# A two-layer gated cross-attention kernel: keys and values projected ahead of the queries, two query projections laid among the first maxima, routing sums and gathers placed elsewhere

**Profiler page.** One profiled execution on the slowest core, in us unless ns is written; L12 is line 12 of the kernel. 1 busy time (PEld: TensorE's weight loads), 2 busy tenths in 40 slices (PEclk: granted clock), 3 DMA queues, 4 the chain that ended last, 5 costly groups with the idle time before them and its releaser, 6 DMA issues.

```text
span 994.1 us, 13572 instructions
## 1 busy us (share of the span) xinstructions
PE 878.8 (88%) x4064; PEld 433.4 (44%) x4065; DVE 653.5 (66%) x1260; ACT 479.7 (48%) x625; POOL 168.6 (17%) x269
## 2 busy tenths in 40 slices
PE   4989999999983999999987779999999969995088
PEld 2542333333351666666654413333333554442077
DVE  5988888888450222222259887888888368688942
ACT  1232777777751111112122216777777666497750
POOL 3330111111118000000028212200001704000000
PEclk9895999999996999999999758999999999998589
DMA  7494746665435010111057891343430000000001
GB/s 230 133 282 81 203 118 161 166 170 145 129 106 175 22 32 32 37 33 35 27 166 229 193 225 39 80 88 82 83 80 8 1 1 0 1 0 0 0 33 53
DMA packets 71259, 91.44 MB, mean 92 GB/s; under 512 B 25894, under 2 KB 56870, under 8 KB 71206
## 3 DMA queue, kind: packets, MB, share of 16 engines
q1 hardware_dynamic: 62844, 67.38, 27.2%
q0 software_dynamic: 5584, 19.93, 6.2%
q10 hardware_dynamic: 2784, 3.54, 1.1%
HBM read 62.99 MB, written 27.44 MB: 91 GB/s over the span
## 4 chain that ended last, share of the span: by engine, by line
PE 77%; DVE 12%; issue 3%; DMA 3%; ACT 2%; POOL 1%; SPq 0%; DVEq 0%; POOLq 0%; ACTq 0%
PE PS L1433 12%; PE PS L1465 12%; PE PS L1454 11%; PE PS L1637 8%; PE PS L1615 8%; PE PS L1704 7%; PE PS L1722 4%; PE PS L1408 3%; PE PS L1571 3%; DVE MX L1078 2%; PE PS L1626 2%; DMA X<-in_x 2%; PE PS L1479 1%; DVE cmx L1344 1%; DMA BIG<-MR 1%
## 5 line engine op out<-in xcount | busy, mean ns | idle before, releaser
L1078 DVE TENSOR_REDUCE MX<-PS 128x1 f32<-128x512 f32 x512 | 320.1, 683 | 43.8 <-PE PS L1433 42.2
L780 ACT ACTIVATE Pt<-PS 128x1024 f32<-128x1024 f32 x256 | 248.6, 1021 | 113.7 <-PE PS L1454 113.7
L1433 PE MATMUL PS<-KSt,BIG 96*128 96x512 bf16 x512 | 189.3, 416 | 9.2 <-DVE PS L1101 5.3
L1454 PE MATMUL PS<-BIG,KSt 99*128 99x512 bf16 x512 | 153.5, 386 | 1.1 <-DMA BIG<-MR 1.1
L1465 PE MATMUL PS<-Pt,VS 128*17 128x512 f32 x1024 | 136.4, 598 | 0.0
L1433 PEld LDWEIGHTS PS<-KSt,BIG 96*128 96x128 bf16 x512 | 41.0, 99 | 163.9 <-DVE MX L1078 108.0
L1170 DVE COPY Pt<-PS 128x512 f32<-128x512 f32 x46 | 29.7, 686 | 87.0 <-PE PS L1626 87.0
L1637 PE MATMUL PS<-BIG,Pt 128*128 x368 | 84.2, 382 | 1.1 <-DVE Pt L1170 1.0
L1615 PE MATMUL PS<-BIG,KSt 128*128 x184 | 84.1, 600 | 0.6 <-DVE KSt L1175 0.4
L1704 PE MATMUL PS<-KSt,BIG 128*128 128x512 f32 x192 | 83.2, 593 | 1.6 <-DVE KSt L1267 0.9
L1454 PEld LDWEIGHTS PS<-BIG,KSt 99*128 99x128 bf16 x512 | 50.4, 99 | 56.2 <-issue 3.6
(11 more groups left out here) (169 smaller groups left out, 1000.8 us busy)
## 6 DMA issues: line engine op xcount, KB each, us to landing
qk_parts<-BIG SPq DMA_DIRECT2D x64, 192.0 KB
BIG<-in_w POOLq DMA_DIRECT2D x12, 1024.0 KB, 5.9
BIG<-qk_parts SPq DMA_DIRECT2D x32, 192.0 KB, 3.3
KSt<-qk_parts SPq DMA_DIRECT2D x32, 192.0 KB, 3.8
v_rows<-BIG SPq DMA_DIRECT2D x8, 544.0 KB
VS<-v_rows SPq DMA_DIRECT2D x32, 136.0 KB, 2.9
BIG<-qk_parts SPq DMA_DIRECT2D x32, 128.0 KB, 3.9
KSt<-qk_parts SPq DMA_DIRECT2D x32, 128.0 KB, 4.0
```

The source lines that it names most:

```text
L780: act.activation(PP[:, 2 * (kc % 2) + half, :, :].rearrange("p h t -> p (h t)"), ST[half], ACT.Exp, scale=DK ** -0.5).then_inc(exp_done, 1)
L1078: dve.tensor_reduce(MX[:, g % 2, i % TB, i // TB:i // TB + 1], ring(i), AX.X, ALU.max, negate=True).then_inc(max_taken, 1)
L1433: pe.matmul(ring(i), QS[0:ROWS, g, h, qc * P:(qc + 1) * P], KS[0:ROWS, g, h, :], start=True, stop=True).then_inc(max_done, 1)
L1454: last = pe.matmul(ST[half][:, i * S:(i + 1) * S], KS[0:ROWS + PARTS, g, h, kc * P:(kc + 1) * P], QS[0:ROWS + PARTS, g, h, :], start=True, ...
```

**Old kernel.**

| | before |
|---|---|
| median of 3 runs | 996.72 us (995.42 to 997.26) |
| the profiled execution | 995.76 us |
| its span | 994.1 us |
| TensorE busy | 878.8 us (88%) |
| VectorE busy | 653.5 us (66%) |
| ScalarE busy | 479.7 us |
| GpSimd busy | 168.6 us |
| granted TensorE clock, mean | 0.931 |

**Computes.**

```python
x = x + tanh(g_xattn[0]) * L0_xattn(layernorm(x), ctx, ctx, W_q, W_k, W_v, W_o)
x = x + tanh(g_ffn[0])   * L0_ffn(layernorm(x), scores, expert_weights, expert_indices, w1, w2, bias)
x = x + tanh(g_xattn[1]) * L1_xattn(layernorm(x), ctx, ctx, Wq, bq, Wk, bk, Wv, bv, Wo, bo)
x = x + tanh(g_ffn[1])   * L1_ffn(layernorm(x), w_gate, w_up, w_down)

def xattn(q_in, k_in, v_in, ...):
    q, k, v = split_heads(q_in @ Wq + bq), split_heads(k_in @ Wk + bk), split_heads(v_in @ Wv + bv)
    scores = einsum('bhqd,bhkd->bhqk', q, k) / sqrt(16)
    out = einsum('bhqk,bhkd->bhqd', softmax(scores), v)
    return merge_heads(out) @ Wo + bo

def L0_ffn(x, ...):                      # xf: tokens x 256
    order = argsort(flat_idx); tok = order // 2
    h = gelu(ragged_dot(xf[tok], w1, tokens_per_expert))
    ys = ragged_dot(h, w2, tokens_per_expert) * flat_w[order][:, None]
    return zeros_like(xf).at[tok].add(ys) + bias
```

**Patch.** The keys and the values of each batch are projected ahead of its queries, in the order k0 v0 k1 v1 q0 k2 v2 q1 k3 v3 (numbers in the order of the layer), and the queries q2 and q3 stand between the first 22 maxima. The second bfloat16 part moves from VectorE to ScalarE. The first norm is in two halves, and x turns into the queries' operand as before. The weights are loaded one by one, keys' first. In layer 1 the key and value weights and the first context are loaded during the experts into spare places, the norm of the batches that take no expert result runs during the last three expert tiles, and the gathers stand two at a time between the parts; the sums for the batches 0 and 1 take two instructions a tile in place of three, and those of batch 1 and its norm stand among the maxima. The routing sums of layer 0 move into the last batch of attention. The rows of ones are written to a tile of their own, stored, and loaded into the stack.

```diff
-        BV = BIG[:, at:at + D]; at += D
-        BQK = BIG[:, at:at + 4]; at += 4
-        TGBO = BIG[:, at:at + D]; at += D
         assert at <= E * KC * FF
...
+        k32 = KSt[:, :].bitcast(F32)
+        CT_NEXT = k32[:, 2048:3072].rearrange("p (c t) -> p c t", c=KC)
+        AW_NEXT = k32[:, 3072:4096].rearrange("p (c n) -> p c n", c=2 * KC)
         XN = Pt[:, :].rearrange("p (i n) -> p i n", i=NT)
+        XN_REST = [OT[:, :, :].rearrange("p q t -> p (q t)").rearrange("p (i n) -> p i n", i=TB),
+                   VS[:, :, :, :, :].rearrange("p g t h d -> p (g t h d)")[:, 0:TB * D].rearrange("p (i n) -> p i n", i=TB)]
         XF = BIG[:, 3 * QC * D:3 * QC * D + NT * D].rearrange("p (i n) -> p i n", i=NT)
...
+        MADE = {("k", 0): 0, ("k", 1): 1, ("q", 0): 2, ("k", 2): 3, ("q", 1): 4, ("k", 3): 5, ("q", 2): 6, ("q", 3): 7}
+        def made(layer, kind, p, c):
+            return KC * (2 * B * layer + MADE[kind, p]) + c
...
+        def qk_bank(kind, p, c):
+            return bank((4 if kind == "q" and p < 2 else 2) + c)
+        def context(layer, p):
+            b = ORDER[layer][p]
+            return CT_NEXT if layer and p == 0 else CT[:, :, b * S:(b + 1) * S]
...
+        def weight(layer, which):
+            return AW_NEXT[:, (which - 1) * KC:which * KC, :] if layer and which else AW[:, which * KC:(which + 1) * KC, :]
...
+        def normed(layer, p):
+            return XN_REST[p] if layer and p < 2 else XN[:, TB * ORDER[layer][p]:TB * ORDER[layer][p] + TB, :]
...
-        NORMS = [("first", range(NT)), ("moe", range(ROUTED)), ("rest", range(ROUTED, NT)), ("back0", range(TB)),
+        NORMS = [("first0", range(2 * TB)), ("first1", range(2 * TB, NT)), ("moe", range(ROUTED)), ("rest", range(ROUTED, NT)), ("back0", range(TB)),
...
+                store_parts(layer, "k", 0)
+                store_values(layer, 0)
+                if layer == 0:
+                    sp.wait_ge(ones_kept, 16)
+                    load_ones()
+                store_parts(layer, "k", 1)
+                store_values(layer, 1)
+                store_parts(layer, "q", 0)
+                store_parts(layer, "k", 2)
+                for j in range(4):
+                    sp.wait_ge(part_out[j], 32 * (n0 + 1))
+                load_stack(layer, 0, 0)
+                store_values(layer, 2)
+                load_stack(layer, 0, 1)
+                store_parts(layer, "q", 1)
+                sp.wait_ge(v_out, 16 * (n0 + 1))
+                if layer:
+                    sp.wait_ge(tr_done, KC * (n0 + 2))
+                load_v(layer, 0, 0)
+                load_v(layer, 0, 1)
+                store_parts(layer, "k", 3)
+                store_values(layer, 3)
+                if layer:
+                    load_ones()
+                load_stack(layer, 0, 2)
+                load_v(layer, 0, 2)
+                store_parts(layer, "q", 2)
+                load_stack(layer, 0, 3)
+                load_v(layer, 0, 3)
+                store_parts(layer, "q", 3)
                 if layer:
                     load_quantised()
...
             sp.wait_ge(scattered, 16 * TOPK * ROUTED)
             load_slots(0, 0, 0)
             load_slots(0, 1, 1)
+            load_biases(sp, 1)
+            sp.dma_start(TGBO[:, :], io["attn_bvo"][1, 1].partition_broadcast(P)).then_inc(ab_in, 16)
...
-                    load_layer(sp, 1)
+                    load_context(sp, 1, 1)
+                    load_weight(sp, 1, 0, awq_in)
+                    load_context(sp, 1, 2)
+                    load_context(sp, 1, 3)
                 store_results(t // 2, t % 2)
...
-                            gather(TB * (n - B) + j)
-            prep(0)
+                low_part(layer, "k", 0)
+                if layer:
+                    gp.wait_ge(ys_out[0], 16 * ((SLOT_TILES + 1) // 2))
+                    gp.wait_ge(ys_out[1], 16 * (SLOT_TILES // 2))
+                    gather(0)
+                    gather(1)
+                low_part(layer, "k", 1)
+                if layer:
+                    gather(2)
+                    gather(3)
+                low_part(layer, "q", 0)
+                low_part(layer, "k", 2)
+                if layer:
+                    gather(4)
+                    gather(5)
+                low_part(layer, "q", 1)
+                if layer:
+                    gather(6)
+                low_part(layer, "k", 3)
+                if layer:
+                    gather(7)
+                low_part(layer, "q", 2)
+                split_max(B * layer, 0)
+                low_part(layer, "q", 3)
...
+            def high_parts(layer, kind, p):
+                for c in range(KC):
+                    act.wait_ge(qk_done, made(layer, kind, p, c) + 1)
+                    wait(act, part_out[slot(kind, c)], 32 * (B * layer + p))
+                    act.activation(part_of(slot(kind, c), 0), qk_bank(kind, p, c), ACT.Identity,
+                                   bias=bias_of(kind, c)).then_inc(hi_done, 1)
+                for c in range(KC):
+                    act.wait_ge(r_done, made(layer, kind, p, c) + 1)
+                    act.activation(part_of(slot(kind, c), 1), RB[:, c, :], ACT.Copy).then_inc(mid_done, 1)
...
+            def rest_of(layer, kind, p, c):
+                at = made(layer, kind, p, c)
+                dve.wait_ge(hi_done, at + 1)
+                wait(dve, lo_done, at - 1)
+                dve.scalar_tensor_tensor(RB[:, c, :], qk_bank(kind, p, c), bias_of(kind, c), part_of(slot(kind, c), 0),
+                                         ALU.add, ALU.subtract).then_inc(r_done, 1)
...
+            def prep_first():
+                rests(0, "k", 0)
+                norm_var("first0")
+                route_ranks()
+                take_values(0, 0)
+                norm_writes("first0", 0, 0, NORM_TILES["first0"])
+                rests(0, "k", 1)
+                take_values(0, 1)
+                link(dve, norm_stats(NORM_TILES["first1"], "first1"))
+                norm_var("first1")
+                rests(0, "q", 0)
+                rests(0, "k", 2)
+                take_values(0, 2)
+                norm_writes("first1", 0, 2, NORM_TILES["first1"])
+                rests(0, "q", 1)
+                rests(0, "k", 3)
+                take_values(0, 3)
+                dve.wait_ge(v_taken, 8)
+                dve.memset(PV, 0.0).then_inc(pv_zero, 1)
+                maxima(0, 0, range(6))
+                rest_of(0, "q", 2, 0)
+                maxima(0, 0, range(6, 10))
+                rest_of(0, "q", 2, 1)
+                maxima(0, 0, range(10, 16))
...
+            def prep_second():
+                rests(1, "k", 0)
+                take_values(1, 0)
+                rests(1, "k", 1)
+                take_values(1, 1)
+                rests(1, "q", 0)
+                rests(1, "k", 2)
+                take_values(1, 2)
+                combine(0)
+                combine(1)
+                rests(1, "q", 1)
+                combine(2)
+                combine(3)
+                dve.wait_ge(combined, TB)
+                link(dve, norm_stats(NORM_TILES["back0"], "back0"))
+                norm_var("back0")
+                rests(1, "k", 3)
+                norm_writes("back0", 1, 2, NORM_TILES["back0"])
+                take_values(1, 3)
+                dve.wait_ge(v_taken, 16)
+                dve.memset(PV, 0.0).then_inc(pv_zero, 1)
+                maxima(B, 0, range(6))
+                rest_of(1, "q", 2, 0)
+                maxima(B, 0, range(6, 8))
+                for i in range(TB, ROUTED):
+                    combine(i)
+                dve.wait_ge(combined, ROUTED)
+                link(dve, norm_stats(NORM_TILES["back1"], "back1"))
+                norm_var("back1")
+                maxima(B, 0, range(8, 10))
+                rest_of(1, "q", 2, 1)
+                norm_writes("back1", 1, 3, NORM_TILES["back1"])
+                maxima(B, 0, range(10, 16))
+                rest_of(1, "q", 3, 0)
+                maxima(B, 1, range(4))
+                rest_of(1, "q", 3, 1)
...
-                for g in range(2):
-                    maxima(n0, g, range(16))
...
+                        if early and not layer and g == 2:
+                            route_tiles()
                         if early and layer and g == 2:
                             weight_scales(0)
                             weight_scales(1)
...
+                            elif g == NG - 2 and not layer:
+                                route_places()
                             elif g == NG - 1:
+                                route_experts()
                                 dve.wait_ge(x_upd, EARLY - 2)
...
                     slots_turned(m, q, 2)
+                if t == SLOT_TILES - 3:
+                    dve.wait_ge(biased, NT)
+                    link(dve, norm_stats(NORM_TILES["rest"], "rest"))
+                elif t == SLOT_TILES - 2:
+                    norm_var("rest")
```

(136 more changed lines are left out.)

260 lines of the change are left out of this document (133 added, 127 removed).

**Estimate beforehand.** Two stretches ahead of attention were taken as bounded by order, not by one engine. Layer 0's 12 us plus layer 1's 16, minus 3 for the routing sums, gave 25 off 996.7: 972 us, range 958 to 986.

**Outcome.** The edit saved 1.8% of the run time.

The kernel after takes 978.05 us (median of four runs, 977.87 to 978.58), against 996.07 us before, run beside it. The ratio is 0.9819, with a 95% interval of 0.9802 to 0.9836: faster by 18 us. The profiled execution took 978.58 us and has a span of 976.6 us.

What follows compares the result with a forecast made beforehand.

Steps and rivals of the forecast that it cites:

- layer 0: Preparation ahead of layer 0's attention: attention starts 12 us earlier than 89.8, after 3 us for four more subtractions.
- layer 1: Preparation ahead of layer 1's attention: attention starts 16 us earlier than 596.5.
- the routing sums: Last attention batch of layer 0, where TensorE already waits for VectorE: moving the sums there gives back 3 us.
- one premise: Start of layer 0 before the change: no projection runs until all of X has landed at 20.0 us and is normalised.
- The first maximum of layer 0: First row-maximum matmul in layer 0: at about 55 us, 15 earlier, with keys starting at about 10 us.
- The stretch of the maxima in layer 0: First maximum to attention start in layer 0: four more subtractions of 0.74 us on VectorE, 3 us.
- The failed step: Layer 1: first maximum at 547 us, 29 earlier; 13 us more VectorE work among the maxima; attention 16 us earlier than 596.5.
- Two terms: Layer 1: 37 us of work plus 3 of waits before the first maximum; 13 us of added VectorE work among the maxima.
- The way to slower: Whole kernel: strict order over five engines idles TensorE, its clock halves, projections eat both gains, about 1000 us; chance 0.05 slower.

**Why the prediction came out as it did.**

The forecast was 972 us, 958 to 986, and faster. The kernel takes 978.05 us against 996.07. The direction and the range held, but the sum was 25 us where 18 were measured, and one term of it failed: in the profiled executions layer 0 gave 14.0 us for the forecast's 12, layer 1 gave 4.8 for 16, and the routing sums cost 2.0 for 3.

**Main cause: layer 0's attention starts 14.0 us earlier (75.57 us in place of 89.57), since TensorE has key and value projections to do until the norm of x is ready, and since the last two query projections fill its gaps among the first maxima.** The forecast said 12 us and named both. TensorE's time up to its first matmul for a row maximum shows how they share it. It got there 20.2 us earlier (50.20 us in place of 70.41): its first matmul started 3.4 us earlier (7.79 us in place of 11.16), it stood idle 6.6 us less after that (1.3 us in place of 7.9, of which 4.5 had been the wait for the norm), and it had 10.3 us less work (41.1 us in place of 51.4). Of that work 7.8 us are two query projections and a turn of x that now come later, by estimate from 0.43 us a matmul and 0.87 us a turn; the rest is mostly matmuls at twice their usual length, of which there were more in the kernel before. The maxima, which carry that later work now, gave 6.2 us back.

The forecast had one premise wrong here: that no projection ran in the kernel before until all of x had landed, at 20.0 us. The keys and values of its first batch ran from 12.04 to 21.2 us. What the change adds there are the keys and values of the second batch, in the 4.5 us in which TensorE waited for the norm.

Runs that took one of the two away show that both count. With the keys held until x had landed, the kernel took 987.45 us, 9.4 more; that is more than this part of the change brought, as it also takes away what the kernel before already did during the loads. With the two query projections of layer 0 ahead of the maxima it took 989.76 us, 11.7 more, of which 3.6 were a store that stood behind loads: with that store issued first, it took 984.46 us, and attention 0 started 7.2 us later than in the kernel after. A kernel without both was not tried, so how the 14.0 us divide between them stays open.

**The first maximum of layer 0.** Forecast at 55 us, measured at 50.20: the first context was in at 7.79 us, not at the estimated 10, and TensorE waited for only 1.3 us afterwards. The slow start was there as forecast: the first eight key matmuls took 6.58 us, later ones 3.60. Their length alone shows it, as the granted clock of that stretch reads 1.00.

**The stretch of the maxima in layer 0** (from that first matmul to the start of attention) was to grow by 3 us, for four subtractions on VectorE. It grew from 19.2 to 25.4, by 6.2. The other 3.2 us are waits that the forecast put at nothing: VectorE stood idle for 1.45 us behind TensorE, which had waited 1.95 us for ScalarE's copy of the turned x, and for 2.06 us behind ScalarE, which had waited 4.94 us for a store of query parts that stood in SyncE's queue behind loads. The misses on the first maximum and on this stretch had opposite signs, hence the good 14 against 12: that is luck.

**The failed step: attention 1 sixteen us earlier by its own preparation.** Measured were 4.8 us between TensorE's first turn of an expert slot and the start of attention 1 (280.5 to 275.6 us; 274.6 to 276.4 in six profiled kernels that have that part as changed). Two terms were too small. The forecast put the first maximum 40 us after the experts, with 37 us of work and 3 of waits; it came 45.9 us after them, and TensorE had 38.6 us of work and 7.3 of waits, 6.6 of these ahead of the turn of x for the third batch. And the forecast let VectorE's added work, 13 us, lengthen the stretch of the maxima from 20.6 to 33.6 us; it took 38.2. VectorE's work was not the fault, though the forecast counted three subtractions where there are four: VectorE was busy for 30.8 us. Missing were its own waits, 5.9 us for TensorE and 0.8 for a square root. TensorE stood idle for 12.6 us there, ahead of the turn of the fourth batch, but VectorE worked through most of that time and lost its 5.9 us mainly after the turn. Both turns stand in TensorE's queue ahead of projections and maxima that need neither gather nor norm.

With the two norms taken of x without the expert results, which this kernel leaves out of them, so that they wait for no gather, the kernel took 963.64 us, 14.4 less, and attention 1 started 11.6 us earlier. Some 4.9 of these 11.6 us are one norm's work, which left the stretch of the maxima in that run; about 6.7 are the waits. So the work per engine was a lower bound, and the order in the queues of TensorE and VectorE set the rest.

The chain behind these waits is gather, sum, statistics, square root on ScalarE, norm, turn. The third batch's sums were held to 522 and 527.6 us by their place behind value and query work on VectorE, which had no idle time just ahead of them. The chain is slow on small things too. The norm's 128x4 multiplication and addition took 1.14 us at 535.56 and 1.08 us at 536.73, where the same addition at 558.64 took 0.16. GpSimd's timeline has its subtractions beside them:

```profile
535.53 2.26 POOL L703 TENSOR_TENSOR BIG<-BIG 128x512 bf16<-128x512 f32 x2 [3.22 <-ACT BIG L850]
```

The Trainium skill, page "SBUF — State Buffer", section "SBUF: two separate sides", states that a VectorE instruction with two SBUF inputs and a GpSimd instruction that reads SBUF take the shared port pair one after the other, whole instruction by instruction. The trace agrees: the two small instructions end at 536.7 and 537.8 us, as GpSimd's two subtractions of 1.1 us each do.

**The routing sums** were to give back 3 us, since TensorE waits for VectorE at the end of attention 0. Measured on the chain of waits: 2.65 us for the last sum alone, and the stretch from the start of attention 0 to the first expert slot grew by 2.0 us. The other two sums were hidden there. With all of them back in the preparation the kernel took 980.78 us (978.82 to 986.14), the same within the intervals. In its profiled execution, the slowest of the four, VectorE's small instructions cost more in the preparation, 3.05 us in place of 1.38 for one group of seven beside GpSimd's subtractions. With only the last sum moved one step up, the stretch took 226.4 us in place of 228.5, and the time, by its ratio of 0.9818 against 0.9819, was not shown to fall.

**The way to slower** (the clock falling in a strict order over five engines, 1000 us) did not come: the mean granted clock rose from 0.931 to 0.940. It does fall among the first maxima of layer 1, to a mean of 0.71 from 540 to 580 us. One part of that rival was real, though: stores in SyncE's one queue do end waits. In the kernel after, ScalarE waits 12.5 us in all for such stores up to 82 us, 4.94 at the longest. With the queries of layer 0 ahead of the maxima the longest was 7.31 us, for a store that stood behind loads; with the store first that kernel took 984.46 us, a ratio of 0.9894 in place of 0.9930. The store's place was not changed in the kernel after itself.

**What to carry to other kernels.**

Sum the work per engine for a lower bound, then walk the queue of the engine that is to be filled, item by item, and give each wait a time: an item that waits for a long chain delays everything behind it that doesn't need it. Price such a wait by what the engine that sets the pace loses in it: 12.6 us of TensorE's idle time cost VectorE less than 6. Work laid among instructions that another engine bounds is worth more than its own length where it also stands between a store and the reuse of its buffer. When sums of small instructions move, look for the step that has idle time on that engine, as one step later they may stand on the chain.

**What was not expected of the hardware.**

- The first projection could start at 7.79 us, where 10 was estimated, with the loads of x still landing until about 19.5 us.
- SyncE's issues took 0.42 us or more each and, with the queries of layer 0 ahead of the maxima, stood without a gap for some 25 us of the preparation of layer 0 (40.3 to 65.5 us); the stores issued among them held ScalarE for 7.31 us.
- A 128x4 VectorE addition took 1.08 us beside a GpSimd subtraction of 128x512, and 0.16 us where GpSimd was idle.
